# A window-attention unit in three steps of two squares, an opening in another order, and a residual summed in PSUM

### What is the reference?

```python
x = x + L0(_gn(x), ...)      # x is (4, 128, 96, 96) float32; _gn is a group norm of 32 groups
x = x + L1(_gn(x), ...)

# L0: 16 heads of 8 channels, windows of 8 x 8 pixels
local = _bn(_conv(x, w_local2, 0), bn2_s, bn2_b) + _bn(_conv(x, w_local1, 1), bn1_s, bn1_b)
qkv = _conv(xp, w_qkv, 0)
dots = jnp.einsum('wnid,wnjd->wnij', q, k) * scale
attn = jax.nn.softmax(dots + bias[None], axis=-1)
out = jnp.einsum('wnij,wnjd->wnid', attn, v)
out = ax + ay + local                       # ax, ay: average pools of out along a column and a row
out = _conv(out, w_dw, (ws - 1) // 2, groups=C)
out = _conv(_bn(out, bnp_s, bnp_b), w_pw, 0)

# L1: a 3x3 convolution per channel with computed weights on one half of the channels,
# a dense 3x3 convolution on the other half, then a 1x1 convolution
return jnp.einsum('nchw,oc->nohw', y, w_fuse) + b_fuse[None, :, None, None]
```

### What does the change do?

- Attention: TensorE's unit of six rounds of one square becomes three steps of two squares. In a step the matmuls with 128 columns of weights (query and key projections, local convolution, weighting of values) stand together, and then those with 64 columns (maxima scores, scores, value projections, the turning of values). Values are turned once a unit for six squares, where it was twice for three. There are four slots of softmax weights instead of three. ACT, POOL and DVE follow the new order.
- Opening: image 0 and the weights are loaded first, images 1 and 2 and the tables after them; clears and fills of the blocked tiles move into the preparation, on POOL and ACT; the first two units' projections go round four PSUM banks instead of one.
- Finish: for image 0 the residual is added by two float32 matmuls with a scaled identity into the PSUM bank of the pointwise result, and ACT writes the sum straight into xr. The loads of images 2 and 3 move to a point in the loops of images 0 and 1.

The core of the diff (waits, semaphore counts and tile declarations that follow from it are left out):

```diff
-                for b in range(3):
-                    load_x(b)
+                load_x(0)
+                sp.wait_ge(s_w, LOADED)
+                load_x(1)
+                for dst, src in later:
+                    sp.dma_start(dst, src).then_inc(s_wb, 16)
+                load_x(2)
                 sp.wait_ge(s_ylo, 2)
                 load_x(3)
+                sp.wait_ge(s_wb, 16 * len(later))
...
+                for slot in range(2):
+                    pool.memset(kblk[slot][0:PIX], 0.0).then_inc(s_zero, 1)
+                    for g in range(2):
+                        pool.memset(kz_lo[slot][g][0:PIX], 0.0).then_inc(s_zero, 1)
+                pool.wait_ge(s_ylo, 1)
+                for s in range(2):
+                    for src, dst in ((slab_hi, yw_hi), (slab_lo, yw_lo)):
+                        pool.tensor_copy(dst[s][:].rearrange("p w (r c) -> p w r c", r=WS),
+                                         windows(src[0], s)).then_inc(s_zero, 1)
+                pool.wait_ge(s_zero, ZEROED + 18)
...
-                for b in range(1, B):
+                act.wait_ge(s_wb, 16 * len(later))
+                act.wait_ge(s_zero, ZEROED)
+                for slot in range(2):
+                    for hh in range(2):
+                        act.activation(shift[slot][hh][0:PIX, :], bias_raw[0:PIX, hh, :], ACT.Copy).then_inc(s_bias, 1)
+                act.activation(bias_q[PIX:P], bias_nraw[PIX:P], ACT.Copy).then_inc(s_bias, 1)
+                root(1)
+                act.wait_ge(s_bias, 5)
+                for slot in range(2):
+                    for hh in range(2):
+                        rows_ = bias_q[PIX:P, hh, :].rearrange("p (h i) -> p h i", h=HALF)
+                        act.activation(kblk[slot][PIX:P, hh], rows_.unsqueeze(2).to_broadcast([PIX, HALF, UW, PIX]), ACT.Copy)
...
-                            turn_maxima()
-                        for x in ((0,), (1, 2), (3,), (4,), (5,), ())[w]:
-                            max_scores(m, s + 1, x)
-                        if w >= 2:
-                            weigh(u, s, w - 2)
-                        elif past(u):
-                            weigh(u - 1, s - 1, w + UW - 2)
-                        taps = range(3 * w // 2, (3 * w + 3) // 2)
-                        if w == 3 and past(u):
+                    for step in range(UW // 2):
+                        if step < 2:
+                            project_free(n, 2 * step)
+                            project(n, s + 2, 2 * step)
+                        local(n, s + 2, range(3 * step, 3 * step + 3))
+                        if step < 2:
+                            project_free(n, 2 * step + 1)
+                            project(n, s + 2, 2 * step + 1)
+                        for w in (2 * step - 3, 2 * step - 2):
+                            if w >= 0:
+                                weigh(u, s, w)
+                            elif past(u):
+                                weigh(u - 1, s - 1, w + UW)
...
                             if m < UNITS:
-                                pe.wait_ge(s_max, 6 * m + 4)
-                            else:
-                                pe.wait_ge(s_ote, 2 * u - 1)
-                            pe.wait_ge(s_norm, 2 * u)
-                        local(n, s + 2, taps[:1])
-                        if w == 3 and past(u):
-                            turn_values(u - 1, 1)
-                        if w == UW - 1:
-                            pe.wait_ge(s_norm, 2 * u + 1)
-                        local(n, s + 2, taps[1:])
-                    if m == UNITS:
-                        pe.wait_ge(s_ote, 2 * u)
-                    turn_values(u, 0)
+                                pe.wait_ge(s_max, 6 * m + UW)
+                                turn_maxima()
+                            if past(u):
+                                turn_values(u - 1)
+                        else:
+                            max_scores(m, s + 1, 3 * step)
+                        scores(u, s, 2 * step)
+                        scores(u, s, 2 * step + 1)
+                        if step < 2:
+                            max_scores(m, s + 1, 3 * step + 1)
+                            max_scores(m, s + 1, 3 * step + 2)
+                        if step == 1:
+                            project_free(n, 4)
+                            project(n, s + 2, 4)
...
+                    slot = (6 * u + w) % SLOTS
+                    act.activation(p32[slot][:], ps_2[w % 2][:], ACT.Exp)
+                    act.activation(p_hi[slot][:], ps_2[w % 2][:], ACT.Exp).then_inc(s_exp, 1)
+
+                def values_out(u):
+
+                    k = u // 2
+                    act.wait_ge(s_ot, u + 1)
+                    if u % 2 == 0 and k >= 2:
+                        act.wait_ge(s_ost[k % 2], 16 * (k // 2))
+                        act.wait_ge(s_two, 2 * k - 2)
+                    src = ps_1[1][:, 0:UN].rearrange("p (f r n) -> p f r n", f=PH, r=WS)
+                    g0 = (LEFT + UC * (u % 2)) // PH
+                    act.activation(o_t[k % 2][:, :, :, g0:g0 + UC // PH].rearrange("p r f n -> p f r n"), src,
                                    ACT.Copy).then_inc(s_ote, 1)
...
+                    rows_due = s % 2 == 0 and u + 4 < UNITS
+                    if u == 0:
+                        hi_parts(n, s + 2, 0)
+                    hi_parts(n, s + 2, 1)
+                    if rows_due:
+                        split_rows(u // 2 + 2, 0)
+                    weights(u, 0)
+                    hi_parts(n, s + 2, 2)
+                    weights(u, 1)
+                    hi_parts(n, s + 2, 3)
+                    if rows_due:
+                        split_rows(u // 2 + 2, 1)
+                    weights(u, 2)
+                    hi_parts(n, s + 2, 4)
+                    weights(u, 3)
                     local_out(t, n, s + 2)
-                    values_out(t, u, s, 0)
-
-                act.wait_ge(s_blanked, BLANKED)
+                    hi_parts(n, s + 2, 5)
+                    if past(u):
+                        values_out(u - 1)
+                    weights(u, 4)
+                    hi_parts(n + 1, s + 3, 0)
+                    weights(u, 5)
...
+                    pool.tensor_tensor(p_lo[slot][:], p32[slot][:], p_hi[slot][:], ALU.subtract).then_inc(s_plo, 1)
 
                 def unit(t, s):
                     u, ahead = STEP * t + s, STEP * t + s + 3
                     if ahead < UNITS:
-                        pool.wait_ge(s_proj, 7 * ahead - 8)
...
+                    lo_parts(n, s + 2, 0)
+                    if past(u):
+                        normalise(u - 1, 0)
+                    lo_parts(n, s + 2, 1)
+                    block_queries(m, s + 1, range(0, 2))
+                    if s % 2 == 0 and u >= 4:
+                        add_local((u - 4) // 2)
+                    for w in range(3):
+                        maxima(m, w)
+                    lo_parts(n, s + 2, 2)
+                    block_queries(m, s + 1, range(2, 4))
+                    lo_parts(n, s + 2, 3)
+                    if past(u):
+                        normalise(u - 1, 1)
+                    for w in range(3, UW):
+                        maxima(m, w)
+                    lo_parts(n, s + 2, 4)
+                    if s % 2 == 0 and u + 4 < UNITS:
+                        split_rows(u // 2 + 2)
+                    lo_parts(n, s + 2, 5)
                     max_operand(m, s + 1)
...
+                for g in range(GL):
+                    lo_parts(0, 0, g)
+                block_queries(0, 0, range(FOUR))
+                fill_queries(0)
+                for g in range(GL):
+                    lo_parts(1, 1, g)
                 for w in range(UW):
                     maxima(0, w)
                 max_operand(0, 0)
+                fill_queries(1)
...
@@ -1518,7 +1573,6 @@
                 load_x(1)
                 for k in range(3):
                     place(0, k)
-                load_x(2)
                 for b in range(B):
                     for n in range(GROUPS):
                         if (now := beside(b, n)) and n % 3 < 2:
@@ -1527,8 +1581,8 @@
                             place(*now)
                         if b or n:
                             store(GROUPS * b + n - 1)
-                    if b == 1:
-                        load_x(3)
+                        if n == 8 and b < 2:
+                            load_x(b + 2)
...
+                    if p == 0:
+                        rows_ = xr[0][:].rearrange("p (r o) -> p r o", r=H // BR)[:, :, (6 * q + j) * W:(6 * q + j + 1) * W]
+                        for half in halves:
+                            mm = pe.matmul(ps_w[j % 2][half, 0:GN].rearrange("p (k r g) -> p r g k", k=PH, r=H // BR),
+                                           scaled[:, half], rows_.rearrange("p r (g k) -> p r g k", k=PH),
+                                           start=False, stop=True)
...
+                    if p == 0:
```

(106 more changed lines are left out.)

131 lines of the change are left out of this document (40 added, 91 removed).

### What does the profiler show before the change?

One profiled execution on the slowest core, in us unless ns is written; L12 is line 12 of the kernel. 1 busy time (PEld: TensorE's weight loads), 2 busy tenths in 40 slices (PEclk: granted clock), 3 DMA queues, 4 the chain that ended last, 5 costly groups with the idle time before them and its releaser, 6 DMA issues. The chain is left out here.

```text
span 2632.2 us, 77634 instructions
## 1 busy us (share of the span) xinstructions
PE 2373.8 (90%) x31302; PEld 1440.1 (55%) x31302; DVE 2070.0 (79%) x3776; ACT 1643.9 (62%) x3047; POOL 1105.6 (42%) x1169
## 2 busy tenths in 40 slices
PE   0279999999999999999999999997799975899899
PEld 0145555555555555555555555554466652566576
DVE  4768888888888888888888888886688857778673
ACT  1147766666667766666666766665688854555453
POOL 1225666666666666666666666665000002000000
PEclk9989999999999999999999999998899996999899
DMA  6224554455445555455444554454999967654742
GB/s 254 80 51 104 120 119 110 108 120 120 105 110 116 119 117 111 109 120 120 106 108 114 120 119 111 110 110 97 243 276 273 270 220 216 180 152 118 214 127 78
DMA packets 268389, 366.86 MB, mean 139 GB/s; under 512 B 175424, under 2 KB 226496, under 8 KB 266496
## 3 DMA queue, kind: packets, MB, share of 16 engines
q1 hardware_dynamic: 263472, 359.42, 53.8%
q10 hardware_dynamic: 4560, 2.48, 0.5%
HBM read 141.20 MB, written 78.64 MB: 84 GB/s over the span
## 5 line engine op out<-in xcount | busy, mean ns | idle before, releaser
L1008 POOL TENSOR_TENSOR p_lo<-p,p_hi 128x512 f16<-128x512 f32 x576 | 682.3, 1185 | 628.2 <-ACT p_hi L926 536.8
L925 ACT ACTIVATE p<-ps 128x512 f32<-128x512 f32 x576 | 343.9, 597 | 136.8 <-PE ps L804 130.9
L1087 DVE TENSOR_REDUCE mx<-ps 128x8 f32<-128x512 f32 x576 | 387.7, 687 | 19.3 <-PE ps L773 10.4
L926 ACT ACTIVATE p_hi<-ps 128x512 f16<-128x512 f32 x576 | 341.0, 592 | 0.0
L1586 PE MATMUL ps_y<-z,wd_hi 128*64 128x384 f16 x864 | 285.9, 331 | 11.1 <-DMA z<-zs_lo 11.1
L710 PE MATMUL ps_l<-slab_hi,wl_hi 128*128 128x384 f16 x864 | 287.9, 333 | 2.3
L712 PE MATMUL ps_l<-slab_hi,wl_lo 128*128 128x384 f16 x864 | 287.1, 332 | 0.0
L711 PE MATMUL ps_l<-slab_lo,wl_hi 128*128 128x384 f16 x864 | 287.0, 332 | 0.0
L1586 PE MATMUL ps_y<-z,ws_hi 128*64 128x384 f16 x864 | 286.0, 331 | 0.0
L1586 PE MATMUL ps_y<-z,wd_lo 128*64 128x384 f16 x864 | 285.7, 331 | 0.0
L1586 PE MATMUL ps_y<-z,ws_lo 128*64 128x384 f16 x864 | 285.5, 331 | 0.0
(11 more groups left out here) (208 smaller groups left out, 6412.6 us busy)
## 6 DMA issues: line engine op xcount, KB each, us to landing
qblk<-qblk SPq DMA_DIRECT2D x192, 384.0 KB, 5.2
attn_d<-o_t SPq DMA_DIRECT2D x48, 416.0 KB, 5.9
rest_d<-rest SPq DMA_DIRECT2D x48, 416.0 KB, 6.0
o_in<-attn_d SPq DMA_DIRECT2D x32, 624.0 KB, 8.8
r_in<-rest_d SPq DMA_DIRECT2D x32, 624.0 KB, 10.3
x_rows<-in_x SPq DMA_DIRECT2D x39, 480.0 KB, 6.2
xb<-in_x SPq DMA_DIRECT2D x8, 2304.0 KB, 17.4
kz_hi<-k_hi SPq DMA_DIRECT2D x192, 96.0 KB, 2.9
```

The costliest lines, as they stand in the source:

```text
L925: act.activation(p32[w % SLOTS][:], ps_2[w % 2][:], ACT.Exp)
L926: act.activation(p_hi[w % SLOTS][:], ps_2[w % 2][:], ACT.Exp).then_inc(s_exp, 1)
L1008: pool.tensor_tensor(p_lo[w % SLOTS][:], p32[w % SLOTS][:], p_hi[w % SLOTS][:], ALU.subtract).then_inc(s_plo, 1)
L1087: dve.tensor_reduce(mx[:, w * HALF:(w + 1) * HALF], ps_1[w % 2][:].rearrange("p (h j) -> p h j", h=HALF), AX.X, ALU.max).then_inc(s_max, 1)
```

### How long did it take before?

| what | before |
|---|---|
| time, median of 3 (lowest to highest) | 2631.2 us (2627.17 to 2634.74) |
| the profiled execution: its time, its span | 2633.95 us, 2632.2 us |
| busy over the span: PE, DVE, ACT, POOL | 90%, 79%, 62%, 42% |
| from 1000 to 1800 us: PE, DVE, ACT, POOL busy | 789.09, 683.24, 552.88, 512.10 us |
| turning of the maxima (once a unit, 96 times) | first at 165.9 us, last at 1817.4 us |
| from 60 to 120 us: PE, DVE, ACT, POOL busy, DMA share | 10.57, 50.06, 5.83, 9.57 us, 0.22 |
| from 2200 to 2300 us: PE, DVE, ACT busy, DMA share | 73.67, 72.34, 47.29 us, 0.73 |

### Faster or slower?

The kernel now needs 3.1% more time.

The changed kernel takes 2712.7 us (median of 4 runs, 2710.38 to 2713.53), against 2630.95 us before. The ratio is 1.0309, with a 95% interval of 1.0291 to 1.0327: it is slower by 82 us, where 2465 to 2568 us was the predicted range. The profiled execution spans 2711.6 us.

The account below looks back on a forecast made before the run. TensorE was taken to bound the attention stage (busy 789 of 800 us). From 2631 us, 70 us for attention, 40 us for the opening and 12 us for the finish came off, giving 2509 us, range 2465 to 2568 us.

Parts of the forecast that it names:

- Saved changes of columns: Attention stage, TensorE: ten fewer changes of weight columns a unit at 0.09 us, 86 us saved over 96 units.
- What the waits take back: Attention stage: projections waiting for their bank in every second unit give 15 us back, leaving 70 us gained.
- strongest way to the other side: Attention: VectorE's bunched in-order chain makes TensorE wait 1.5 us more a unit, losing 144 us; 2649 us; slower had 0.04.
- The opening: Start of the kernel to the first projections: moved fills, four banks and earlier weights' preparation save 40 us together.
- the earlier start of the weights' preparation: Opening: preparation starts earlier on a VectorE busy 50 of 60 us there, saving about 14 us.
- moved fills and four banks: Opening: moved fills save 11 us, and projections through four banks instead of one about 15 us.
- The finish: After attention: residual addition leaves VectorE and image loads move; 12 us saved, all from the loads.
- counting those products as nothing: Finish: the two float32 matmuls a group that TensorE gets for the residual were taken to cost nothing.
- the moved loads: Finish: convolution waits of 13.8 and 16.1 us for rows, beside whole-image loads, shrink by about 12 us.

### Why was the prediction wrong?

The prediction was 2509 us, faster with a chance of 0.94; the kernel took 2712.7 us, slower by 3.1%. The main cause of the loss is that VectorE reads the maxima scores too late in its own order. The new unit asks for three of them in a step. VectorE takes them in a row: in the first step behind the blocking of queries and, in every second unit, the adding of the local part, in the second step behind another blocking, a low part and the normalising. TensorE, which has two banks for them, stands before the third. TensorE's idle time between the first and the last unit rose from 26.4 to 244.9 us, and 242.3 us of idle time are put down to that one matmul. With nothing changed but the reading of the first score of each step, moved ahead of that work on VectorE (in the second step ahead of the low part and the normalising alone), the kernel took 2577.4 us, 135 us less, and the wait was 1.1 us in 1500 us. That mends the loss but gives no gain over the old order: with the old unit put back, and the new opening and finish kept, the kernel took 2570.7 us.

Point by point:

- **Saved changes of columns: held.** The prediction counted ten changes fewer a unit at 0.09 us, 86 us in all, from the distance of two starts. PE's busy time between the first and the last unit fell by 80.8 us. In 26 units of the changed kernel at a granted clock of 1.00 it was 16.21 us a unit, against 17.16 us before: 0.96 us less before rounding, or 0.096 us a change. Other pairs of runs give 0.06 to 0.115 us, since busy time also moves with the waits: with both readings moved ahead, and the same changes of columns and clock, it was 16.01 us. The Trainium skill states, on the page "TensorEngine Tiling (Array Packing)", in "Key Properties", that changing the tiling mode drains TensorE. The later start at a change, by 0.09 to 0.10 us, fits that.
- **What the waits take back: this step failed.** The prediction gave 15 us back, because VectorE's 14.8 us of work fit into a unit of 16.5 us. The idle time that came was 218.5 us. VectorE's sum of work did nearly stay (1408.37 us before, 1440.89 us after, between the first and the last unit), so the sum was the wrong measure. What counted was its place in its list at each hand-over. TensorE waits for a reading, VectorE's next low part then waits for the projection that TensorE had behind its wait, and the idle time of both goes into the unit: VectorE was idle for 348 us of 1789.2 us, and for 243 us of 1651.5 us before. The prediction had named just this as its strongest way to the other side, TensorE waiting 1.5 us more a unit, with 2649 us, and gave 0.04 to all that is slower. TensorE's idle time rose by 2.3 us a unit (218.5 us in 95). How long each wait is follows what stands ahead of the readings: 2.22 us with the adding of the local part (1.95 us) ahead of them and 0.39 us without it; in the second step 1.72 us where two blockings of queries took 2.24 us, 0.86 us where they took 0.75 us.
- **Why the old order did not have it.** There the maxima scores came one a round, two in one round only, and readings stood between the other work on VectorE as they came. PE's waits for them were 15.6 us in 1600 us. With the old unit put back PE's idle time was 0.24 us a unit again, as before. No run changed the old unit step by step, so that the one a round is what spared it is argued from the lists.
- **Asking later on TensorE did not cover the wait.** With the third score asked for one stretch later, behind 1.5 to 2 us of other matmuls, the kernel took 2708.4 us. TensorE then waited at the projections' bank (181 us in 1500 us) and VectorE for the score (124 us), because VectorE's low parts stand behind that reading.
- **The two steps' waits are not a sum.** With only the second step's reading ahead the gain was 10 us, with only the first step's 85 us, with both 135 us. In the first of these the wait of 2.22 us in every second unit stayed. The waits for maxima readings fell from 204.2 to 103.2 us in 1500 us, but 60 us came back at the value projection, and PE's busy time rose by 0.35 us a unit while the granted clock fell from 0.99 to 0.97.
- **The opening: right, one term undersized.** Expected 40 us, measured 48.5 us. The undersized term is the earlier start of the weights' preparation, 14 us: the last coefficients were ready at 110.15 us before and at 87.44 us after, which gives 22.7 us. Before, VectorE had waited 26.6 us for ScalarE's first root, which stood behind the issue of all loads on ScalarE; after, 0.27 us. From there to the first reading of maxima it took 52.0 us before (162.13 us) and 26.2 us after (113.66 us): 25.8 us by moved fills and four banks, where 11 and 15 us, 26 in all, were expected.
- **The finish: the number is right, its source only in part.** Expected 12 us, measured 9.8 us after the last turning. Three stretches make it up. From the last turning to the first depthwise matmul it took 4.2 us more than before (57.4 against 53.2 us), which belongs to the end of the new unit: with the old unit put back it was 52.9 us. From there to image 0's moments, where two float32 products a group stand in place of VectorE's addition, it took 1.8 us less (341.5 against 343.3 us), so counting those products as nothing held. The rest took 12.2 us less (406.1 against 418.3 us). The prediction put 12 us down to the moved loads. The two waits for z, 13.8 and 16.1 us, did go from the chain, but two of 14.7 and 14.5 us for the next image's depthwise rows are in it now. TensorE's idle time in that stretch fell from 40.6 to 30.5 us. No run moved the loads alone, so it is not shown that they brought it.

What is left open: with both readings ahead, 1.38 us a unit of idle time remain, nearly all at the projections' one bank, against 0.24 us in the old unit. No run tried to take that away, so whether the saved columns can be had in full is not known.

### What carries over to other kernels?

When matmuls are regrouped for TensorE's sake, the readers of its results have to be regrouped with them. Count, for each bank, how many products are asked for before the reader gets to the first, and what stands ahead of that reading in the reader's own list. An engine's sum of work under the length of a unit (14.8 of 16.5 us here) does not say that it arrives in time: follow one unit by hand through both lists, hand-over by hand-over. When the consumer comes late, look at its order before the producer's: here two moved readings on VectorE were worth 135 us, moving the third product on TensorE 4 us. And check a mended part against the old one in its new surroundings: the mended unit was still 6.7 us behind.

### What did the runs show of the hardware?

- A change between 128 and 64 columns of weights delays the next start on TensorE by 0.09 to 0.10 us. By busy time of whole units at a granted clock of 1.00 it is 0.096 us between the kernel before and the changed one (ten fewer gave 0.96 us), and 0.06 to 0.115 us over all pairs of runs.
- A short wait can be followed by a stretch at the lower clock. With square 3's reading alone moved, TensorE's wait of 2.22 us was followed by a stretch in which the granted clock of 4 us was 0.62. Its matmuls started 0.32 us apart and not 0.17 us, which is the lower of the two levels, 1.2 against 2.4 GHz. In windows of 100 us the clock of that run stayed at 0.95 to 0.98 from 200 to 1900 us. The changed kernel has waits of 2.22 us too, and its clock was 1.00 from 1000 to 1500 us, 0.97 in two other stretches of 100 us: the wait alone does not decide it. The Trainium skill, page "TensorE: Matmul & The Clock Gate", section "A second HAM failure mode: psum-queue depth-cycling", states that a kernel which idles briefly and often between groups of matmuls, as it goes round its PSUM banks, can fall back and forth between the levels. The run in which square 3's reading alone was moved fits that, with 0.62 behind the wait and 1.00 some 8 us on. The changed kernel, with waits at the same bank, does so seldom.
- A float16 operation of VectorE had very different lengths in the same place: the blocking of queries (128x768) took between 0.40 and 1.31 us, and its mean rose from 536 ns before to 679 ns after, 55 us more in all. In every second unit two of them took 2.24 us where two took 0.75 us in the next, and TensorE's wait behind them was 0.86 us longer. What slows them was not tried.
